# Graph layer with GRU: a chunk's transposes kept together on VectorE, and its four-block piece put first

### What is the reference?

```python
# x: 8192 x 128, adj: 8192 x 8192, all float32; mostly zeros in adj, random values elsewhere
agg = adj @ states
msg = jax.nn.relu(agg @ W_msg.T + b_msg)
gi = msg @ W_ih.T + b_ih;  gh = states @ W_hh.T + b_hh      # each split in r, z, n
r = sigmoid(i_r + h_r); z = sigmoid(i_z + h_z); n = tanh(i_n + r * h_n)
h = (1.0 - z) * n + z * states
out = layernorm(x + h)
```

### Which lines change?

The piece of a chunk that is split in all four blocks is its first and no longer its last, and the blocks left to GpSimd move with it from (2, 2, 3, 3) to (3, 2, 2, 3). On DVE only the subtraction of two pieces ago stays between transposes (from the third on); that of a chunk's third piece follows the fourth transpose and the gate steps of that place. One gate step moves from piece 10 to 11, and the second tanh on ScalarE from 9 to 10.

```diff
     def split_blocks(s):
-        return PER if s % PER == PER - 1 else SPLIT
+        return PER if s % PER == 0 else SPLIT
     def pool_blocks(s):
-        return (2, 2, SPLIT, SPLIT)[s % PER]
+        return (SPLIT, 2, 2, SPLIT)[s % PER]
...
-        highs = [sb(f"high{k}", [P, split_blocks(PER - HALVES + k) * ROWS], f32r) for k in range(HALVES)]
+        highs = [sb(f"high{k}", [P, split_blocks(k) * ROWS], f32r) for k in range(HALVES)]
...
@@ vector
-            def lows(t, s, first):
-                for back in range(LAG, LAG + 2):
-                    k = s - back
-                    if k < 0 and first:
-                        continue
-                    tile, piece = (t, k) if k >= 0 else (t - 1, PIECES + k)
-                    for b in vector_blocks(piece):
-                        if b - pool_blocks(piece) == back - LAG:
-                            subtract_low(tile, piece, b, first and k >= 0)
+            def low_now(t, s, first):
+                if s % PER >= LAG:
+                    subtract_low(t, s - LAG, pool_blocks(s - LAG), first)
+            def low_after(t, s, first):
+                if s % PER == PER - 1:
+                    subtract_low(t, s - 1, pool_blocks(s - 1), first)
...
-                if s == 10:
+                if s == 11:
                     ve.wait_ge(gated, u + 1)
                     ve.wait_ge(n_mm, u + 1)
                     nc.vector.tensor_tensor(mixed, ps_n[:, :], mixed, ALU.add).then_inc(cand_in, 1)
-                if s == 11:
                     ve.wait_ge(z_done, u + 1)
                     nc.vector.scalar_tensor_tensor(ps_h[:, :], tanh_z, 3.0, ps_h[:, :],
                                                    ALU.add, ALU.mult).then_inc(state_scaled, 1)
+            def finish(u, s):
+                if s == 11:
                     ve.wait_ge(cand_done, u + 1)
                     nc.vector.scalar_tensor_tensor(mixed, tanh_z, 1.0, ps_n[:, :],
                                                    ALU.subtract, ALU.mult).then_inc(cand_scaled, 1)
...
                 for s in range(PIECES):
                     turn(t, s, False)
-                    lows(t, s, False)
+                    low_now(t, s, False)
                     gru(t - 1, s)
+                    low_after(t, s, False)
+                    finish(t - 1, s)
                     early(t, s)
@@ scalar
             def copy_highs(t, s, first):
-                for back in range(2):
-                    k = s - back
-                    if k < 0 and first:
-                        continue
-                    tile, piece = (t, k) if k >= 0 else (t - 1, PIECES + k)
-                    for b in vector_blocks(piece):
-                        if b - pool_blocks(piece) == back:
-                            copy_high(tile, piece, b, first and k >= 0)
+                for b in vector_blocks(s):
+                    copy_high(t, s, b, first)
...
                     nc.scalar.activation(tanh_z, ps_z[:, :], ACT.Tanh, bias=half_bias[:, 1:2],
                                          scale=0.5).then_inc(z_done, 1)
+                if s == 10:
                     act.wait_ge(cand_in, u + 1)
                     nc.scalar.activation(ps_n[:, :], mixed, ACT.Tanh,
                                          bias=bias[:, B_IN:B_IN + 1]).then_inc(cand_done, 1)
@@ tensor
-                    nc.tensor.matmul(ps[:, :], x_whole[:, s // PER, s % PER, :], turned[:, s % RING, SPLIT, :],
+                    nc.tensor.matmul(ps[:, :], x_whole[:, s // PER, s % PER - 1, :], turned[:, s % RING, SPLIT, :],
                                      start=start, stop=False)
```

More of the change, by code:

```diff
@@ L121, in gated_graph_layer @@
         turned = sb("turned", [P, RING, PER, ROWS])
-        highs = [sb(f"high{k}", [P, split_blocks(PER - HALVES + k) * ROWS], f32r) for k in range(HALVES)]
-        lows_of = [sb(f"low{k}", [P, split_blocks(PER - HALVES + k) * ROWS], f32r) for k in range(HALVES)]
+        highs = [sb(f"high{k}", [P, split_blocks(k) * ROWS], f32r) for k in range(HALVES)]
+        lows_of = [sb(f"low{k}", [P, split_blocks(k) * ROWS], f32r) for k in range(HALVES)]
         x_high = sb("x_high", [P, TILES, SPLIT * D], f32r)
@@ L318, in split_x @@
                                       x_split[:, x_tiles(q), 0:SPLIT * D]).then_inc(x_high_done, 1)
-                last = (q + 1) * PER - 1
-                nc.vector.tensor_copy(x_high_last[:, q, :], x_split[:, last, SPLIT * D:]).then_inc(x_high_done, 1)
+                full = q * PER
+                nc.vector.tensor_copy(x_high_last[:, q, :], x_split[:, full, SPLIT * D:]).then_inc(x_high_done, 1)
                 nc.vector.tensor_copy(x_whole[:, q, :, :],
-                                      x_split[:, last - SPLIT:last, SPLIT * D:]).then_inc(x_whole_done, 1)
+                                      x_split[:, full + 1:full + PER, SPLIT * D:]).then_inc(x_whole_done, 1)
                 if low_by_vector(q):
                     ve.wait_ge(x_high_done, 2 * (q + 1))
-                    nc.vector.tensor_tensor(x_low_last[:, q, :], x_split[:, last, SPLIT * D:],
+                    nc.vector.tensor_tensor(x_low_last[:, q, :], x_split[:, full, SPLIT * D:],
                                             x_high_last[:, q, :].bitcast(fp32), ALU.subtract).then_inc(x_low_done_ve, 1)
@@ L397, in gru @@
                                                    ALU.add, ALU.mult).then_inc(state_scaled, 1)
[L398 to L403, removed]
                 if s == 14:
@@ L413, in gru @@
                         nc.vector.bn_aggr(moments[:, h, :], stats[:, h, :]).then_inc(moments_done, 1)
+            def finish(u, s):
+                if s == 11:
+                    ve.wait_ge(cand_done, u + 1)
+                    nc.vector.scalar_tensor_tensor(mixed, tanh_z, 1.0, ps_n[:, :],
+                                                   ALU.subtract, ALU.mult).then_inc(cand_scaled, 1)
+                    ve.wait_ge(state_scaled, u + 1)
+                    ve.wait_ge(cand_scaled, u + 1)
+                    nc.vector.tensor_tensor(mixed, ps_h[:, :], mixed, ALU.subtract).then_inc(total_done, 1)
             def last_gru():
@@ L486, in _ @@
                 turn(0, s, True)
-                lows(0, s, True)
+                low_now(0, s, True)
+                low_after(0, s, True)
                 early(0, s)
@@ L491, in _ @@
                     turn(t, s, False)
-                    lows(t, s, False)
+                    low_now(t, s, False)
                     gru(t - 1, s)
+                    low_after(t, s, False)
+                    finish(t - 1, s)
                     early(t, s)
-            for s in range(PIECES - LAG, PIECES):
-                for b in vector_blocks(s):
-                    subtract_low(TILES - 1, s, b, False)
             last_gru()
@@ L704, in split_low @@
             def split_low(q):
-                last = (q + 1) * PER - 1
+                full = q * PER
                 pool.wait_ge(x_high_done, 2 * (q + 1))
-                nc.gpsimd.tensor_tensor(x_low_last[:, q, :], x_split[:, last, SPLIT * D:],
+                nc.gpsimd.tensor_tensor(x_low_last[:, q, :], x_split[:, full, SPLIT * D:],
                                         x_high_last[:, q, :].bitcast(fp32), ALU.subtract).then_inc(x_low_done_pool, 1)
@@ L780, in products @@
                     rhs = highs[s % HALVES][:, b * ROWS:(b + 1) * ROWS]
-                    nc.tensor.matmul(ps[:, :], x_block(x_low, x_low_last, s, b), rhs, start=False, stop=False)
+                    nc.tensor.matmul(ps[:, :], x_block(x_low, x_low_last, s, b), rhs,
+                                     start=start and b == 0 and split_blocks(s) == PER, stop=False)
                     last = nc.tensor.matmul(ps[:, :], x_block(x_high, x_high_last, s, b), rhs, start=False, stop=False)
```

### What did one profiled run look like?

How to read it: one execution, slowest core, us unless ns; L and a number is a source line. 1 busy time by engine, 2 the same in 40 slices (tenths; PEclk the granted TensorE clock), 3 DMA queues, 4 the chain that set the end, 5 groups by cost and what they waited for, 6 DMA issues and landing times.

```text
span 898.8 us, 12427 instructions
## 1 busy us (share of the span) xinstructions
PE 861.6 (96%) x3372; PEld 624.9 (70%) x3372; DVE 784.6 (87%) x738; ACT 612.3 (68%) x647; POOL 785.2 (87%) x330
## 2 busy tenths in 40 slices
PE   4789999999999999999999999999999999999995
PEld 2457676777777777777777776777777777777774
DVE  4698798989989889898989989898998989899883
ACT  1366767777777777677767766777777677777772
POOL 3579889899999989999998999899899989989992
PEclk9999999999999999999999999999999999999998
DMA  9999999899999999999999999999999899999920
GB/s 259 353 353 341 303 316 342 298 335 318 330 330 355 330 300 342 329 318 335 333 342 314 326 337 300 338 351 340 319 334 320 296 349 335 337 315 338 330 72 24
DMA packets 151742, 281.68 MB, mean 313 GB/s; under 512 B 5032, under 2 KB 18735, under 8 KB 151727
## 3 DMA queue, kind: packets, MB, share of 16 engines
q1 hardware_dynamic: 78454, 144.98, 49.9%
q10 hardware_dynamic: 73272, 136.52, 45.5%
HBM read 277.29 MB, written 4.19 MB: 313 GB/s over the span
## 4 chain that ended last, share of the span: by engine, by line
PE 77%; DVE 7%; DMA 5%; issue 4%; ACT 3%; POOL 2%; ACTq 2%; DVEq 0%; POOLq 0%
PE ps_even L781 9%; PE ps_even L782 9%; PE ps_even L793 9%; PE ps_odd L781 9%; PE ps_odd L793 9%; PE ps_odd L782 8%; PE ps_even L776 8%; PE ps_odd L776 7%; DVE turned L348 4%; DMA raw<-in_adj 4%; ACT high L545 2%; POOL low L699 2%; DMA raw<-in_x 1%; DVE low L356 1%; PE ps_m L833 1%
## 5 line engine op out<-in xcount | busy, mean ns | idle before, releaser
L699 POOL TENSOR_TENSOR low<-turned,high 128x1024 fp32r<-128x1024 f32 (+1 forms) x256 | 753.9, 2964 | 81.6 <-ACT high L545 28.1
L348 DVE STREAM_TRANSPOSE turned<-raw 128x2048 f32<-128x2048 f32 x256 | 581.5, 2290 | 81.4 <-DMA raw<-in_adj 78.8
L545 ACT ACTIVATE high<-turned 128x1536 fp32r<-128x1536 f32 (+1 forms) x256 | 407.8, 1593 | 167.0 <-POOL low L699 73.1
L781 PE MATMUL ps_even<-high,x_low 128*128 128x512 f32 x384 | 192.1, 500 | 4.7 <-ACT high L545 4.7
L781 PE MATMUL ps_odd<-high,x_low 128*128 128x512 f32 x384 | 192.3, 501 | 3.1 <-ACT high L545 3.1
L555 ACT ACTIVATE ps_high<-high 128x512 f32<-128x512 f32 x192 | 115.7, 602 | 82.9 <-DVE low L356 75.9
L782 PE MATMUL ps_even<-high,x_high 128*128 128x512 f32 x384 | 151.2, 394 | 0.0
L782 PE MATMUL ps_odd<-high,x_high 128*128 128x512 f32 x384 | 151.0, 393 | 0.0
L356 DVE TENSOR_TENSOR low<-turned,ps_high 128x512 fp32r<-128x512 f32 x192 | 124.7, 649 | 1.8 <-ACT ps_high L555 1.8
L793 PE MATMUL ps_odd<-low,x_high 128*128 128x512 f32 x384 | 109.2, 393 | 1.2 <-POOL low L699 1.2
L793 PE MATMUL ps_even<-low,x_high 128*128 128x512 f32 x384 | 109.3, 392 | 0.1
(11 more groups left out here) (145 smaller groups left out, 603.4 us busy)
## 6 DMA issues: line engine op xcount, KB each, us to landing
raw<-in_adj SPq DMA_DIRECT2D x126, 1024.0 KB, 12.5
raw<-in_adj ACTq DMA_DIRECT2D x126, 1024.0 KB, 13.4
rows<-in_x SPq DMA_DIRECT2D x16, 256.0 KB, 11.0
out<-work SPq DMA_DIRECT2D x15, 256.0 KB, 9.3
raw<-in_x ACTq DMA_DIRECT2D x8, 256.0 KB, 10.0
raw<-in_x SPq DMA_DIRECT2D x8, 256.0 KB, 9.2
raw<-in_adj ACTq DMA_DIRECT2D x4, 512.0 KB, 13.8
raw<-in_adj SPq DMA_DIRECT2D x4, 512.0 KB, 13.3
```

Of the source, the lines that this page charges most:

```text
L348: nc.vector.transpose(dst, src).then_inc(piece_turned, 1)
L545: nc.scalar.activation(highs[s % HALVES][:, 0:n * ROWS], turned[:, s % RING, 0:n, :].rearrange("p b r -> p (b r)"), ACT.Copy).then_inc(hig ...
L699: nc.gpsimd.tensor_tensor(lows_of[s % HALVES][:, 0:n], turned[:, s % RING, :, :].rearrange("p b r -> p (b r)")[:, 0:n], highs[s % HALVES][ ...
L781: nc.tensor.matmul(ps[:, :], x_block(x_low, x_low_last, s, b), rhs, start=False, stop=False)
```

### How long did it take before?

| | before |
|---|---|
| median of 3 runs | 900.34 us (899.36 to 900.91) |
| the profiled execution | 900.61 us, span 898.8 us |
| TensorE busy, share of the span | 861.6 us, 96% |
| DVE | 784.6 us, 87% |
| ScalarE | 612.3 us, 68% |
| GpSimd | 785.2 us, 87% |
| DMA | 281.68 MB, mean 313 GB/s |
| a transpose on DVE | 2.29 us, 256 of them; 78.8 us of idle time before them was waiting for DMA |
| a rounding on ScalarE | 1.49 us for three blocks, 1.92 us for four |
| one step of the chain on TensorE | 0.23 us for a float32r product of 512 columns, 0.86 us for a float32 one |

### Did it help?

Slower: a run takes 12.5% more time than it did.

The change made the kernel slower by an eighth: 1011.43 us (1008.12 to 1015.57, six runs) against 899.25 us, a ratio of 1.125 with a 95% interval of 1.122 to 1.129. The forecast was 897 us.

The account below looks back on a forecast made before the run. TensorE was taken to set the time in steady state, with some 8 us to win back. From 900.3 us, less 2.5 (steady part) and 1.3 (tail), plus 0.4 (start): about 897 us, 80% between 890 and 904.

Parts of the forecast that it names:

- What bounds the kernel: Steady state: TensorE, busy for all of 240 to 400 us, sets the time; some 8 us can be given back.
- The request on ScalarE's queue: Freed half of raw: SyncE requests sooner; ScalarE, behind a copy waiting for DVE, gains less; 2.5 us won in all.
- The span of the transposes: A chunk's four transposes on DVE: 11.3 to about 10 us with gate steps, about 0.6 us less in light chunks.
- The four-block piece in front: Chunk start: 1.92 us rounding before any product stalls 0.15 us in each of 64 chunks; about 909 us; slower 0.25.
- Tail and start: Last GpSimd subtractions 1.1 us and last low products 0.23 us less; first piece's four-block rounding 0.4 us more.

### Why was the prediction wrong?

**The main cause.** The two queues that load each chunk half and half had requested at the same moment before the change, and 0.8 us apart after it: the rotation gives the third piece a block for DVE, and ScalarE's copy of that block, which waits for DVE behind the fourth transpose, stands ahead of ScalarE's request. The queue that requests second starts its new transfer about 6 us after its request (2.0 us when both request together). In the changed kernel it spends 2.7 us of that, in the median, on the rest of the chunk before, and then moves nothing for 3.4 us. So each of the two works alone for a part of every chunk, at about 220 GB/s instead of 340 to 360 for both: 62 of 160 us instead of 18. This is shown both ways: with ScalarE's request alone held back by 0.6 us, the unchanged kernel took 1023.9 us instead of 901.0; with both queues held back by the same event it took 911.3 us instead of 898.1; and with ScalarE's request moved ahead of the copy that waits for DVE, the changed kernel took 919.2 us instead of 1011.4.

**The sum that fits.** A slot of `raw` is requested, lands, is transposed, and is requested anew, and each such cycle serves two chunks. Around 538 us of the changed kernel: request 537.53, landed 557.04 (19.5 us), first transpose 557.06, fourth one done 567.80. Before: request 529.37, landed 543.78 (14.4 us), first transpose 545.61. In the mean of the requests between 240 and 850 us, landing took 19.2 us after the request instead of 14.9, the wait from there to the first transpose 0.1 instead of 0.4, and the four transposes 10.1 instead of 10.9. The cycle grew from 26.2 to 29.4 us, or 1.6 us for each of its two chunks. The interval of a chunk, measured by itself, rose from 13.13 to 14.78 us, and 1.65 us for each of 64 chunks are 106 of the 112 us lost.

**What bounds the kernel: the step was too narrow.** The prediction said that TensorE sets the time and that some 8 us could be won back. TensorE was busy all through, but the slot's cycle stood right behind it: before the change DVE waited 63 us for chunks between 100 and 850 us. The prediction took these waits to be covered, mostly, by pieces in hand for TensorE. A chunk that took 1.65 us longer came through almost in full.

**The request on ScalarE's queue: the step that failed.** The prediction saw that ScalarE asks for its half only behind a copy that waits for DVE, and booked this as "gains less". It was nearly the whole result: with this request moved ahead of the copy, 92 of the 112 us came back. The lateness itself was of the size that one reads from the order, about 0.65 us; its price was not, since 0.6 us late on one queue alone cost 123 us in the kernel before, and 0.6 us late on both cost 13. So the term that was missing is what the gap does to the transfers themselves: the halves on ScalarE's queue landed 17.3 us after their issue instead of 13.4.

**The DMA share gives no warning.** The windows read for the prediction had a DMA share of 0.99 at 327 GB/s, and its sum has no term for a change of that rate. In the changed kernel the share is 1.06 at 286 GB/s: it counts the time that packets take, and a packet of 2 KB takes 161 ns while one queue works and 95 ns while both do. The Trainium skill ("DMA: Bandwidth & Descriptors", section "Issuing engines are not separate DMA queues") says that DMAs of several engines run on the same 16 DMA engines and that starting them from several engines saves only the time to initiate them. The first half is not in conflict with these traces. The second is, at 220 GB/s for one queue and 340 to 360 for two, and the measurement decides.

**The span of the transposes: right.** Foretold was a fall from 11.3 to about 10 us in the chunk of the gate steps, and it was 10.1 us; in a tile's other three chunks the fall of about 0.6 us came too (medians 10.1 to 9.5, 10.7 to 10.1 and 11.3 to 10.7 us). It could not pay while the half chunks on one queue landed 4 us later. And once the requests were together, the new order on DVE cost time instead of winning 2.5 us: 919.2 us with it, 899.7 us with the old order and the same rotation of the pieces. In the slower of these two, DVE waited 67.2 us for ScalarE's copies ahead of its subtraction behind the fourth transpose, and TensorE waited 16.0 us for the low part of the state that DVE makes; how the 19 us divide between these and the 7 requests that still came apart was not tried.

**The four-block piece in front: no danger.** The strongest way to a slower kernel was said to be the 1.92 us rounding ahead of any product of a chunk, at 909 us. With the rotation alone and the two requests together, the kernel took 899.7 us against 899.7 for the kernel before (ratio 1.000, 0.997 to 1.002). So this is not what made the kernel slower.

**Tail and start: right in size.** The last two subtractions on GpSimd fell from 6.96 to 5.85 us, the 1.1 us foretold, and the first rounding grew from 1.48 to 1.91 us, the 0.4 us foretold. Terms of that size don't show in a total that moved by 112 us.

**What stays open.** Why the second queue starts late is not settled. Which queue is first doesn't matter: in the changed kernel with SyncE's request held back until ScalarE had requested 0.5 us ahead of it, SyncE's loads landed late (15.7 us from issue against 12.1), and the kernel took 1006.2 us. The rest of the chunk before isn't the reason, since a queue that was dry at its request started 5.3 to 6.1 us later as well (8 chunks of that kernel). With only SyncE's second megabyte held back, behind ScalarE's first request in 49 of 63 chunks, the changed kernel took 1011.0 us, so the late queue doesn't stand behind all that the other asked for. The Trainium skill ("Perfetto Trace Analysis", section "DMA Instruction — HWDGE (DVE, Sync)") describes one descriptor generator that is locked for exclusive use while it serves a request, and counts the wait for that lock into the recorded time of the request. A request on ScalarE's queue took 0.37 us in the changed kernel and 0.39 before (medians), so the trace shows no wait of microseconds there.

### What carries over to other kernels?

Where two queues load the halves of one buffer, put both requests right behind the same event, and look in the program order of each issuing engine at what stands ahead of its request: a wait on a third engine there is paid in the transfer, not in the wait. Compare the landing times of the two queues and the GB/s in short windows, since the DMA share doesn't fall when the rate does. A reordering that shortens a buffer's use should be judged by when its last requester can ask, not by when it is free.

### What did the hardware show that was not expected?

- One queue alone moved about 220 GB/s, both together 340 to 360, at about the same DMA share; a 2 KB packet took 161 ns against 95.
- Two requests at the same moment: the first queue starts 0.97 us after its request, the second 2.0 us (medians of the kernel before, from the packets), also where a queue had been dry. With ScalarE's request 0.57 us late in the same kernel: 2.4 and 6.1 us. With the order turned round, and 0.55 us between them, the second started 5.7 us after its request.
- How small a gap does harm was not tried. In the kernels whose requests were otherwise together, ScalarE's half landed 14.5 to 14.7 us after SyncE's request (medians) where the gap was at most 0.13 us, and 17.5 to 19.2 us in the only four cases with a gap of 0.28 to 0.36 us.
- The queues come together again by themselves. After single requests that came 0.5 us or more apart, the next half chunk, requested together, landed after 14.5 to 15.9 us instead of 18.4 to 19.3. The changed kernel stays slow because its program order sets the gap anew at every chunk (0.53 us at least).
